# An identity matmul of 512 bf16 columns in front of the scores of every pair of heads

## What was changed

In `scores`, behind the waits of the pair and in front of its matmuls, one matmul writes 512 columns to the first bank of the pair's `pS` buffer. Its weights are the bf16 identity (128 x 128), its moving operand the same identity read four times. It raises no semaphore. The score matmuls that follow write the same bank with start=True for the first of each half. It is the same in both stages.

```diff
@@ -1062,6 +1062,9 @@
                     pe.wait_ge(turned_parts, 2 * NT)
                 if p >= 2:
                     pe.wait_ge(max_ready, p - 1)
+
+                pe.matmul(pS[p % 2][:, 0], consts["ident_bf16"], consts["ident_bf16"].unsqueeze(1).to_broadcast([P, 4, P]), start=True,
+                          stop=True, skip_group_check=True)
                 for t, (at, start, end) in enumerate(spans):
                     for j in range(2):
                         row = SLOT * (first + j)
```

## What the kernel has to compute

```python
# x: (16, 256, 256), float32
# layer 1: 16 heads of 16 dims, causal
scores = jnp.einsum('bhqd,bhkd->bhqk', q, k) / math.sqrt(D)
scores = jnp.where(causal, scores, -jnp.inf)
attn = jax.nn.softmax(scores, axis=-1)
op = jnp.einsum('bhqk,bhkd->bhqd', attn, v)

# layer 3: 32 heads of 8 dims, 8 key/value heads, no mask
k = jnp.repeat(k, group, axis=2)
v = jnp.repeat(v, group, axis=2)
scores = jnp.einsum('bqhd,bkhd->bhqk', q, k) * scale
attn = jax.nn.softmax(scores, axis=-1)
out = jnp.einsum('bhqk,bkhd->bqhd', attn, v)

x = _layernorm(x + _L0_attn_ref(...)); x = _layernorm(x + _L0_ffn_ref(...))
x = _layernorm(x + _L1_attn_ref(...)); x = _layernorm(x + _L1_ffn_ref(...))
x = _layernorm(x + _L2_attn_ref(...)); x = _layernorm(x + _L2_ffn_ref(...))
x = _layernorm(x + _L3_attn_ref(...)); x = _layernorm(x + _L3_ffn_ref(...))
```

## Where the time went without the edit

| | us |
|---|---|
| time, median of 3 runs | 699.41 (696.04 to 702.74) |
| the profiled execution, its own time | 698.55 |
| its span, slowest core | 696.8 |
| spans of the 8 cores | 687.9 to 696.8 |
| granted TensorE clock, mean by core | 0.812 to 0.822 |
| TensorE matmul busy | 529.9 (76%) |
| TensorE weight load busy | 438.2 (63%) |
| VectorE busy | 476.8 (68%) |
| GpSimd busy | 284.0 (41%) |
| ScalarE busy | 225.6 (32%) |

### Profiler output for the unedited kernel

The page is one execution under the profiler, slowest core; times in us unless marked ns, Lnnn a source line. Parts: engine busy times, 40 slices in busy tenths (PEclk is TensorE's granted clock), DMA queues, the critical chain, the costliest instruction groups (busy, mean ns, idle before and its releaser), DMA issues. The chain is left out here.

```text
span 696.8 us, 9972 instructions; the slowest of 8 cores (687.9 to 696.8 us)
## 1 busy us (share of the span) xinstructions
PE 529.9 (76%) x3578; PEld 438.2 (63%) x3578; DVE 476.8 (68%) x885; ACT 225.6 (32%) x401; POOL 284.0 (41%) x287
## 2 busy tenths in 40 slices
PE   2489999993689687679577697964766689998485
PEld 2489999993278675345466576753665455554485
DVE  1587888964756759968546589996685976753244
ACT  1443333330343235324243310000331545545231
POOL 0026555630614447757112373630463555541001
PEclk9999999998689986956888879987786655558898
DMA  8980121200011011120020200100101010000100
GB/s 173 218 282 2 59 95 46 69 1 1 0 33 54 1 61 54 32 81 25 1 66 16 69 0 24 45 24 2 38 23 47 1 46 24 12 1 12 45 1 32
DMA packets 13921, 31.61 MB, mean 45 GB/s; under 512 B 2736, under 2 KB 5936, under 8 KB 13488
## 3 DMA queue, kind: packets, MB, share of 16 engines
q1 hardware_dynamic: 12336, 26.25, 13.7%
q0 software_dynamic: 1536, 4.72, 1.9%
HBM read 28.08 MB, written 2.88 MB: 44 GB/s over the span
## 5 line engine op out<-in xcount | busy, mean ns | idle before, releaser
L373 POOL TENSOR_TENSOR all_lut_buffers<-all_lut_buffers 128x384 f32<-128x384 f32 x180 | 188.6, 1048 | 204.8 <-DVE all_lut_buffers L355 194.1
L355 DVE TENSOR_SCALAR all_lut_buffers<-all_lut_buffers,all_lut 128x384 f32<-128x384 int32 x192 | 96.4, 533 | 0.0
L553 PE MATMUL s_pH<-s_xT,all_of_ffn 128*128 128x256 f32 x368 | 58.3, 313 | 11.6 <-DVE s_xT L638 11.6
L553 PEld LDWEIGHTS s_pH<-s_xT,all_of_ffn 128*128 128x128 f32 x368 | 54.2, 220 | 13.4 <-DVE s_xT L638 13.4
L472 POOL TENSOR_TENSOR s_rstd<-s_mean_var,all_eps 128x2 f32<-128x2 f32 x16 | 3.4, 210 | 130.8 <-DVE s_mean_var L463 130.8
L1192 ACT ACTIVATE s_probs<-s_pST 128x1024 f32<-128x1024 f32 (+1 forms) x48 | 45.8, 954 | 33.1 <-PE s_pST L1088 17.2
L1269 DVE TENSOR_REDUCE s_q_pad<-s_pS 128x4 f32<-128x1024 f32 x32 | 39.1, 1221 | 19.0 <-PE s_pS L1069 18.8
L1069 PE MATMUL s_pS<-s_kT,s_qT 24*128 24x256 f32 (+1 forms) x192 | 33.9, 460 | 7.8 <-DVE s_q_pad L1269 5.7
L1970 PE MATMUL s_pQ<-s_xT,a_q 128*128 128x256 f32 x192 | 33.4, 317 | 8.4 <-DVE s_qT L2161 5.0
L1069 PEld LDWEIGHTS s_pS<-s_kT,s_qT 24*128 24x128 f32 (+1 forms) x192 | 21.2, 281 | 27.5 <-issue 17.3
L1109 PE MATMUL s_pV<-s_probs,s_v 128*32 128x256 f32 (+1 forms) x384 | 37.2, 527 | 1.4 <-ACT s_probs L1192 1.4
(11 more groups left out here) (229 smaller groups left out, 1201.5 us busy)
## 6 DMA issues: line engine op xcount, KB each, us to landing
a_split_raw<-in_a_q SPq DMA_DIRECT2D x4, 512.0 KB, 11.5
a_split_raw<-in_a_out SPq DMA_DIRECT2D x4, 512.0 KB, 7.0
all_shared<-in_f_act SPq DMA_DIRECT2D x1, 1024.0 KB, 9.8
all_shared<-in_f_mul SPq DMA_DIRECT2D x1, 1024.0 KB, 11.8
all_shared<-in_f_down SPq DMA_DIRECT2D x1, 1024.0 KB, 13.7
a_split_raw<-in_f_act SPq DMA_DIRECT2D x2, 512.0 KB, 6.1
a_split_raw<-in_f_mul SPq DMA_DIRECT2D x2, 512.0 KB, 8.5
a_split_raw<-in_f_down SPq DMA_DIRECT2D x2, 512.0 KB, 3.5
```

Of the source, the lines that this page charges most:

```text
L355: dve.tensor_scalar(term, self.index[:, c % 2], float(v), self.lut[:, v:v + 1], ALU.is_equal, ALU.mult).then_inc(self.made, 1)
L373: pool.tensor_tensor(total, total, self.term[:, (sums - 1) % self.RING], ALU.add).then_inc(self.added, 1)
L553: last = pe.matmul(bank[:, side], weights[:, wp, c, m * P:(m + 1) * P], xT[:, par, xp, c], start=side == 0 and c == 0 and (wp, xp) == prod ...
```

## Measured

Change in run time: +2.0%.

With the change the kernel takes 713.75 us (median of 5 runs), against 699.41 us before on the same chip: ratio 1.0204, 95% interval 1.0156 to 1.0252. It is slower by 14.3 us. A few executions, such as one of 726.83 us after the change, have a lower granted clock on one die; the medians include them, the ratios and intervals leave them out.

A forecast was written before the change was run, and what follows sets the result against it. It took TensorE at the low clock to bound the 32-head stage; a risen clock would give back 14 us there and some 2 us in the causal stage, 699.4 - 16 = 683 us, range 673 to 715.

The forecast's parts named there:

- the strongest way to the other side: 32-head stage: clock stays at 0.50, every added column is paid on a full TensorE, 714 us; slower by over 1% 0.33.
- The bottleneck: 32-head stage: TensorE bounds it, 18.96 of 20 us busy at clock 0.50, VectorE 14.16 us.
- one identity matmul would probably tip the clock: 32-head stage: 0.40 us added in some 3.3 us lifts the clock, held slightly likelier than not.
- The idea behind it: Attention stages: rows in use, not busy share alone, decide the clock level; full-array columns can lift it.
- The price at the low clock: Both stages: 32 x 0.40 = 12.8 us in the 32-head stage, about 2 us in the causal one, 714 us.
- all on the path: 32-head stage: the whole 12.8 us of added matmuls lengthens the kernel if the clock stays low.
- the 2 us of the causal stage: Causal 16-head stage: added matmuls cost about 2 us if the clock stays low.
- 2 us of gain if it rose: Causal 16-head stage, 300 to 325 us: a risen clock gives back some 2 us.
- The gain at the high clock: 32-head stage: TensorE's 18.96 us fall towards 10, VectorE's 14.16 then bind, 20 us become about 16.
- the 14 forecast for a low clock of 70 us: 32-head stage: a risen clock gives back 14 us over the 70 us of low clock.

## Looking back

### Why the prediction was wrong

The prediction was 683 us, with 714 us named as the strongest way to the other side; the kernel takes 713.75. Below, the span of the maxima is the time from VectorE's first to its last maxima in the 32-head stage, one instruction per pair of heads.

- **The main cause, measured.** The change adds 512 columns per pair to a TensorE that limits most of the 32-head stage at the lower of its two clock levels (1.2 GHz), and the clock does not rise. The span of the maxima goes from 87.0 to 97.0 us, and the work behind the last maxima, up to the next stage's second input, from 39.4 to 44.4 us. With the identity matmul in this stage alone the kernel took 712.68 us, in the causal stage alone 699.21 us, against 699.96 before on the same chip.
- **The bottleneck: right for most of the stage.** It read TensorE as what bounds the 32-head stage, at a granted clock of 0.50 with VectorE at 14.16 us of 20. VectorE's wait for the scores is 18.8 us before and 30.2 after, and TensorE is busy 19.83 of 20 us after. Up to the tenth pair VectorE is the full one (17.30 of 17.30 us before).
- **The step that failed: that one identity matmul would probably tip the clock.** It took the clock's rise for the likelier case. In the 32-head stage seven of eight cores stayed at 0.50, after its first 3 us, to the last maxima; the eighth had 1.00 for some 17 us and finished them in 89.7 us. In a run with the matmul in that stage alone, none of the eight rose.
- **The idea behind it: right in kind, wrong in amount.** It said that rows in use count, not the busy share alone. With two identity matmuls per pair the clock rose on all eight cores for a part of the stage, and the kernel took 697.32 us, slightly less than before (ratio 0.9952, 0.9915 to 0.9988). With the same number of columns in 24 of the 128 rows it stayed at 0.50 on all eight, and the kernel took 720.39 us. The Trainium skill, page "TensorE: Matmul & The Clock Gate", section "What's actually happening", has the clock set by how busy the array has been lately. The profile's busy share disagrees with that if it is read alone: 19.63 us of 20 at 0.50 with the narrow matmuls, 17.92 of 20 at 0.99 with the full ones.
- **The price at the low clock: near in sum, by another division.** It had 12.8 us in the 32-head stage, 32 times 0.40 us and all on the path, and 2 us in the causal one. The 0.40 was read where the next matmul takes the whole array (128*128). In front of the scores, which take 24 rows of it, it is 0.53 or 0.54 us, some 17 us for 32. They were not all on the path: up to the last maxima TensorE is busy 16.0 us more, its idle time falls from 10.3 to 4.3 us, and the maxima come 10.0 us later. Another 5.0 us came behind the last maxima, where nothing was added, because the clock rose about 12 us after them and not about 5. One core of the run with the matmul in the causal stage alone shows this by itself: 44.3 us behind the maxima with a late rise, 39.3 to 39.5 on the others. A price per matmul that was too low, "all on the path" and the 2 us of the causal stage, which were too much, and the missing 5.0 nearly cancel, so it is in part luck that 714 us meets the measured time.
- **The causal stage: no price and no lasting gain.** It expected 2 us of cost if the clock stayed low, and 2 us of gain if it rose. The clock did rise there (0.50 to 1.00 at 315 to 320 us), but VectorE is busy 4.96 to 5.00 us of 5 in much of the stage. The maxima there span 64.5 us in place of 65.2, and from the first of them to the first of the 32-head stage it is 280.4 us in place of 280.1 (core 5).
- **The gain at the high clock: right in rate, not reached in extent.** It let 20 us become about 16. In the run with two identity matmuls per pair, six pairs at 1.00 took 14.04 us where the same six took 18.35 before, so 20 us become 15.3. But even there seven of the cores were at 0.50 for some 30 us at a stretch, and on six of them the maxima span 85.5 us, 1.5 less than before. The core that had 1.00 for most of the stage needed 78.9 us for the maxima and 36.8 behind them, 10.7 us less than before together, against the 14 forecast for a low clock of 70 us (it lasted some 89). No run had one identity matmul per pair and a clock of 1.00 throughout, so what that would give is not shown.

That 512 columns in front of a matmul on a part of the array take longer than 0.40 us stands in the trace of the kernel before as well, 0.54 us from start to start in the causal stage:

```profile
312.97 0.61 PE L1051 MATMUL s_pS<-all_mask_qk,all_ident_bf 128*128 128x256 bf16 x2
313.51 0.69 PE L1088 MATMUL s_pST<-s_qT,s_kT 49*128 49x256 f32 x4
```

The price is that of TensorE's time at the low clock. With the same matmul ahead of the transposed scores, the stretch from the first maxima to the next stage's second input takes 142.2 us; ahead of the scores it takes 141.5, without it 126.4. That the first two lie so close is in part luck, since in the first the clock rises before the last maxima and in the second behind them. The price grows with the columns: the maxima span 87.0, 92.6 and 97.0 us for none, 256 and 512.

Open: what makes the clock rise at a given moment. In the one profiled execution of each, 256 columns per pair raised it for a while on four of eight cores, 512 on one or none, 1024 on all; 512 ahead of the transposed scores raised it on one core for some 7 us, and there the maxima still took 100.5 us. That rows which do nothing in the result help rests on one pair of runs, 128 rows against 24; how many are needed was not found.

### What to carry to other kernels

Work added to raise TensorE's clock is a bet: on a full engine at the low level its columns are paid, here 10.0 us up to the last maxima and 5.0 us behind them for 32 matmuls of 512 columns, unless the clock really rises. Read the granted clock of the stage on every core, not the busy share, to see whether it did. And the reward was small: 0.5% at best here, bought with twice the columns of the change, since on most cores the clock was up for only a part of the stage, and VectorE, at 17.33 of 20 us once it was, leaves little more to win.

### What the runs showed of the hardware that was not expected

- TensorE can be busy 78.66 of 80 us (556 to 636 us, core 5, after the change) and stay at 1.2 GHz. The rows of its matmuls matter: adding 1024 columns a pair with 128 rows raised the clock, adding them with 24 rows did not.
- The clock's rise is not graded by the added columns. In one profiled execution each, 256 gave it on four cores, 512 on one or none.
- A matmul of 512 bf16 columns at 1.2 GHz took 0.40 us from its start to that of a next matmul on the whole array, and 0.53 or 0.54 us to that of a next one on 24 or 49 rows of it.
- Cores with the same clock history agree to 0.1 us: 87.0 or 87.1 on all eight before, 85.5 on six with two identity matmuls, 100.8 on all eight with the narrow ones. The differences between cores in this stage go with those of the clock.
- A rise that comes 7 us later costs 5 us in a stretch whose instructions are the same: 44.3 us on one core and 39.4 on others of one execution.
